# Causal masks of the attention scores: a minimum on VectorE in place of mask matmuls on TensorE

**Profile.** The page is one execution under the profiler, slowest core; times in us unless marked ns, Lnnn a source line. Parts: engine busy times, 40 slices in busy tenths (PEclk is TensorE's granted clock), DMA queues, the critical chain, the costliest instruction groups (busy, mean ns, idle before and its releaser), DMA issues.

```text
span 755.4 us, 11213 instructions
## 1 busy us (share of the span) xinstructions
PE 710.6 (94%) x3522; PEld 417.0 (55%) x3522; DVE 475.5 (63%) x1252; ACT 452.1 (60%) x905; POOL 382.2 (51%) x251
## 2 busy tenths in 40 slices
PE   1857799999999999999999999999999999999996
PEld 1743556656565656556565655556565655555443
DVE  5697656665747566665747665675747565676544
ACT  2545266667666666676666666676666666674452
POOL 1021238284655748373755648383745648373720
PEclk9967599999999999999999999999999999999999
DMA  5173630908154360808063361808063351709023
GB/s 162 36 178 74 137 74 10 204 6 179 32 124 93 71 140 17 201 1 186 25 133 85 78 132 23 195 1 197 13 140 78 87 123 30 174 1 197 22 29 102
DMA packets 42039, 71.57 MB, mean 95 GB/s; under 512 B 6747, under 2 KB 27995, under 8 KB 41980
## 3 DMA queue, kind: packets, MB, share of 16 engines
q1 hardware_dynamic: 35324, 66.00, 37.9%
q0 software_dynamic: 6144, 4.72, 3.8%
q10 hardware_dynamic: 512, 0.13, 0.1%
HBM read 14.17 MB, written 5.65 MB: 26 GB/s over the span
## 4 chain that ended last, share of the span: by engine, by line
PE 87%; DVE 3%; DMA 1%; issue 1%; POOL 0%; ACT 0%; DVEq 0%; ACTq 0%
PE AV L481 20%; PE SM L448 13%; PE ST L463 10%; PE ST L464 9%; PE XB L416 8%; PE XB L490 4%; PE XB L526 4%; PE XB L426 3%; PE XB L371 3%; PE XB L373 2%; PE XB L372 2%; PE XB L510 2%; PE ST L469 2%; DVE silu_work L1135 1%; PE XB L435 1%; PE XB L517 1%
## 5 line engine op out<-in xcount | busy, mean ns | idle before, releaser
L1289 POOL TENSOR_TENSOR prob_sums<-prob_sums,probs 128x1024 f32<-128x1024 f32 (+3 forms) x105 | 199.7, 1902 | 84.5 <-ACT probs L787 68.3
L982 DVE CUSTOM_DVE_ANT_0 SM<-SM,causal_of_max 128x128 f32<-128x128 f32 (+3 forms) x256 | 126.9, 497 | 79.1 <-PE SM L448 75.8
L448 PE MATMUL SM<-KM,QM 96*128 96x512 f32 (+3 forms) x384 | 169.3, 447 | 5.0 <-DVE row_max L982 2.5
L787 ACT ACTIVATE probs<-ST 128x512 f32<-128x512 f32 (+3 forms) x320 | 131.8, 460 | 60.4 <-PE ST L469 45.9
L463 PE MATMUL ST<-cross 128*128 128x512 f32 (+3 forms) x384 | 139.2, 369 | 2.2 <-DMA QM<-minus_max_row 1.4
L985 DVE TENSOR_REDUCE row_max_halves<-SM 128x1 f32<-128x512 f32 x128 | 88.4, 691 | 70.7 <-PE SM L448 68.1
L464 PE MATMUL ST<-QM,KM 97*128 97x512 f32 (+3 forms) x384 | 131.4, 348 | 0.0
L448 PEld LDWEIGHTS SM<-KM,QM 96*128 96x128 f32 x384 | 73.0, 191 | 104.0 <-issue 43.9
L463 PEld LDWEIGHTS ST<-cross 128*128 128x128 f32 x384 | 73.5, 191 | 40.2 <-issue 25.0
L1275 POOL DMA_INDIRECT residual_and_experts<-expert_rows,slot_token_pair x32 | 51.5, 1610 | 79.6 <-DMA residual_and_experts<-expert_rows,slot_token_pair 71.9
L1255 POOL TENSOR_TENSOR qk_lo<-qk,qk_hi 128x1024 f32<-128x1024 f32 x32 | 75.9, 2374 | 22.8 <-ACT qk_hi L718 22.8
(11 more groups left out here) (149 smaller groups left out, 1106.0 us busy)
## 6 DMA issues: line engine op xcount, KB each, us to landing
cross<-qk_hi SPq DMA_DIRECT2D x64, 256.0 KB, 5.4
cross<-qk_lo SPq DMA_DIRECT2D x64, 256.0 KB, 6.6
KM<-qk_hi SPq DMA_DIRECT2D x32, 256.0 KB, 4.2
QM<-qk_hi SPq DMA_DIRECT2D x32, 256.0 KB, 5.2
w_gate_up<-in_gup SPq DMA_DIRECT2D x16, 192.0 KB
w_raw<-in_w SPq DMA_DIRECT2D x16, 128.0 KB
w_down<-in_dwn SPq DMA_DIRECT2D x16, 96.0 KB
token_table<-attn_out_T SPq DMA_DIRECT2D x1, 1280.0 KB, 6.0
```

The source lines that it names most:

```text
L448: mm(SM[:, g % 2, 0:w], QM[b][0:MROW, a, ib * P:(ib + 1) * P], KM[b][0:MROW, a, j0:j0 + w], start=True, stop=True).then_inc(S["max_scores" ...
L787: fn(probs(s, i)[:, a, :], ST[:, a, 0:w], ACT.Exp).then_inc(S["probs_ready"], 1)
L982: v.tensor_tensor_reduce(SM[:, g % 2, 0:w], SM[:, g % 2, 0:w], causal[:, CH - w:CH], 1.0, NEG, ALU.add, ALU.max, o).then_inc(S["max_taken" ...
L1289: g_.tensor_tensor(sums, sums, probs(s, i), ALU.add).then_inc(S["sums_added"], 1)
```

**Old kernel.**

- median of 3 runs: 759.47 us (757.97 to 760.6)
- profiled execution: 757.22 us, span 755.4 us
- granted TensorE clock, mean: 0.972 of full speed
- PE busy: 710.6 us (94%), 3522 matmuls
- DVE busy: 475.5 us (63%)
- ACT busy: 452.1 us (60%)
- POOL busy: 382.2 us (51%)

**Task.**

```python
q = _rmsnorm((x @ Wq).reshape(B, T, H, D), q_rms_w)   # B=2, T=1024, H=16, D=64
k = _rmsnorm((x @ Wk).reshape(B, T, H, D), k_rms_w)
gate = softplus(einsum('bthd,hd->bht', k, u_n) / sqrt(D))
bias = -dist * omega_eff * gate
bias = where(causal, bias, -inf)
scores = einsum('bihd,bjhd->bhij', q, k) / sqrt(D) + bias
attn = softmax(scores, axis=-1)
y = einsum('bhij,bjhd->bihd', attn, v).reshape(B, T, H * D)
out = x + y @ Wproj + ffn(xn)      # ffn: 32 experts, top 8, capacity 128, hidden 96
```

**Modification.** The two matmuls that add a constant mask to the diagonal block of ST (identity times a block of 0 and -1e30) go. VectorE instead takes the minimum of that block, both heads in one instruction, with a constant bound (1e30 where the key is visible, -1e30 where it is not), and this releases the exponentials of both heads. It stands in VectorE's queue behind the first maximum of the chunk's turn and ahead of all else in it.

```diff
+DVE_MASKS = (0, 1, 2, 3, 8, 9, 10, 11)
...
+        bound = sb("causal_bound", [P, P])
...
-                last = mm(o, KM[b][0:MROW + 1, a, keys], QM[b][0:MROW + 1, a, q0:q0 + w], start=False, stop=not diag)
+                last = mm(o, KM[b][0:MROW + 1, a, keys], QM[b][0:MROW + 1, a, q0:q0 + w], start=False, stop=not diag or i in DVE_MASKS)
                 if not diag:
                     last.then_inc(S["scores"], 1)
+                elif i in DVE_MASKS:
+                    last.then_inc(S["bare_scores"], 1)
                 elif a == 1:
                     for h in range(2):
                         mm(ST[:, h, 0:P], ident_b, mask_kq, start=False, stop=True).then_inc(S["scores"], 1)
...
+            def mask_scores(s, i):
+
+                k = len(DVE_MASKS) * s + DVE_MASKS.index(i) + 1
+                dve.wait_ge(S["bare_scores"], 2 * k)
+                v.tensor_tensor(ST[:, :, 0:P], ST[:, :, 0:P], bound[:, :].unsqueeze(1).to_broadcast([P, 2, P]), ALU.min
+                                ).then_inc(S["scores"], 2)
...
+            v.tensor_scalar(bound[:, :], masks[:, P:2 * P], 2.0, -NEG, ALU.mult, ALU.add)
...
                     for g in maxima[0:1]:
                         max_chunk(s + 1, g)
+                    if i in DVE_MASKS:
+                        mask_scores(s, i)
```

More of the change, by code:

```diff
@@ L237, in layer @@
             "bias_ready", "bias_rows_0", "bias_rows_1",
-            "max_scores", "max_taken", "max_ready", "mrow_ready", "mrow_in", "scores", "probs_ready",
+            "max_scores", "max_taken", "max_ready", "mrow_ready", "mrow_in", "bare_scores", "scores", "probs_ready",
             "pv_done", "sums_added", "sum_ln", "sum_inv", "y_ready", "proj_added",
```

**Forecast.** TensorE was taken to bound the kernel, busy 94% of the span. Per stage 1.7 us lost against 1.0 gained, 0.7 us in some fifteen stages, about +10 us, less a few from later slack: 766 us, range 749 to 780.

**Effect.** The kernel now needs 5.3% more time.

The changed kernel takes 797.26 us (796.16 to 804.55), against 759.0 us in the runs of the kernel before taken with it. The medians lie 38 us apart; the ratio estimated from all these runs is 1.0526, 95% interval 1.0498 to 1.0554. The forecast was 766 us, within 749 to 780.

The account below looks back on a forecast made before the run.

Parts of the forecast that it names:

- The gain from TensorE: Dropped mask matmuls free at most about 0.13 us of TensorE per diagonal chunk, eight a stage, 1.0 us a stage.
- The loss at i=3: At i=3 the minimum queues behind VectorE's addition and maximum, so the scores of i=4 start about 1.0 us later.
- The losses at i=8 and i=9: There the minimum stands ahead of maxima that TensorE already waits for through SM's two buffers; charged 0.4 and 0.3 us.
- slack of 1 to 2 us hides it: At i=0, 1, 10 and 11 TensorE's other work (values, projections, experts) hides the wait for the minimum; no loss charged.
- The sum over stages: 1.7 us lost against 1.0 gained, 0.7 us in each of some fifteen stages, about +10 us.
- later slack gives a few back: After the sum of about +10 us, later slack returns a few us of it.
- The strongest way to the other side: TensorE's existing waits for VectorE absorb the lost time at i=3, 8 and 9; about 748 us; faster by over 0.3%: 0.27.
- 16 us for the matmuls alone: Mask matmuls' time over sixteen stages at 1.0 us each; 743 us if nothing else moved.

**Why the prediction was wrong.**

The direction was right and the size was not: 766 us was forecast, 7 us more, and 797 us measured, 38 us more.

**Main cause.** The minimum is a new link between scores and exponential, in the queue of an engine with other work in a fixed order. Since each head has one bank of ST, the PSUM tile of the scores, TensorE's next scores wait behind it, and so does the rest of VectorE's queue while the minimum waits for the scores. A stage has twelve chunks of scores, i=0 to 11, eight of them masked. In the middle of the kernel each stage grew by 1.91 us. That is 0.78 us gained by dropping the mask matmuls (with no mask at all a stage took 41.53 us against 42.31), 0.35 us lost to VectorE's load (a stand-in of equal length that nothing waits for: 41.88 us), and 2.34 us lost to the link (the changed kernel: 44.22 us), of which 1.00 us at i=3 and about 0.4, 0.3 and 0.4 us at i=1, 8 and 10. Fifteen stages make about 29 of the 38 us. With the minimum in the chunks i=3 and i=8 alone the kernel took 791 us, with it in the six others alone 773 us.

**The gain from TensorE** was put at 0.13 us in each of eight chunks, 1.0 us a stage. The size is right in six of them, 0.12 to 0.13 us. At i=3 and i=8 it is 0.01 and 0.04 us, because TensorE waits there for others, and a stage gains 0.78 us. The two chunks for which a loss was forecast were thus credited with a gain that a waiting engine cannot have.

**The loss at i=3** was put at 1.0 us from the queue (maximum, minimum, exponential, scores). Measured: the step grew from 1.82 to 2.81 us, and TensorE waits 0.96 us. With the maximum moved behind the minimum 0.65 us of it came back. This step of the forecast was right, in its size and in its mechanism.

**The losses at i=8 and i=9** were put at 0.4 and 0.3 us, and those at i=0, 1, 10 and 11 at none; i=2 was left out. Against the run with no mask they were 0.66 us at i=8, none at i=9, 0.38 and 0.42 us at i=1 and i=10, and 0.14 us at i=2. All losses of a stage were put at 1.7 us and came to 2.69. This is the step that failed within the stage. At i=8, 0.33 us is VectorE's load; the other 0.33 us is time by which the minimum starts later than a free operation would, because it waits for the last scores, and by which the row maxima behind it come later. At i=1 and i=10, "slack of 1 to 2 us hides it" was read from TensorE's work in between alone. What decides is when the minimum gets its turn. At i=1 it stands behind two casts and a copy, at i=10 behind the gate's small operations. The timeline of the changed kernel at i=1 and 2:

```profile
448.79 1.09 ACT L792 ACTIVATE prob_sums<-ST 128x512 f32<-128x512 f32 x2 [0.84 <-DVE ST L1000]
...
449.90 1.20 ACT L740 ACTIVATE KM<-XB 32x512 fp32r<-32x512 f32 x2
...
451.34 0.69 DVE L974 COPY attn_out_T<-XB 128x512 f32<-128x512 f32 x1 [0.71 <-ACT KM L740]
...
452.24 0.43 DVE L1000 TENSOR_TENSOR ST<-ST,causal_bound 128x256 f32<-128x256 f32 x1 [0.21 <-DVE attn_out_T L974]
...
452.79 0.87 ACT L792 ACTIVATE probs<-ST 128x384 f32<-128x384 f32 x2 [1.69 <-DVE ST L1000]
453.34 0.39 PE L466 MATMUL ST<-cross 128*128 128x256 f32 x1 [0.19 <-ACT probs L792]
```

The scores of i=1 were finished by about 450.5. The exponential of i=0 had waited 0.84 us for its own minimum, so ScalarE's casts behind it came late (in one stage read in both kernels they ended 1.44 us after the first scores of i=1, against 0.85 before). The copy waited for these casts, the minimum for the copy, ScalarE again for the minimum, and TensorE for ScalarE. So part of what i=0 costs shows at i=1, and the two engines wait for each other by turns, which no sum over one engine shows.

**The sum over stages** was 0.7 us net for each of fifteen, 10 us, with "later slack gives a few back", for which no row was given. It was 1.91 us, which is 18 of the 31 us between forecast and result, and no slack gave anything back: steps i=4 to 7 together kept their length, 17.50 and 17.54 us. In the profiled executions 10 of the 39 us lie outside these fifteen times 1.91: 2.8 us before the first scores, about 5 us from the last stage on, and single longer stages. The forecast had no term for these, nor for the granted clock, which fell to 0.50, 1.2 GHz, in some of these places. After the wait of 1.48 us at the start of the last stage the clock was 0.50 from 752 to 756, where the kernel before had 1.00, and from that stage to the end it averaged 0.85 against 0.98, in 44.1 us against 39.2. How those 4.9 us divide between the clock and the waits themselves was not measured apart; the missing clock from 750 to 758 is worth at most about 3.4 us, an estimate from the granted clock of 0.50 to 0.74 there, if TensorE set the pace all along. Of the 2.8 us before the first scores, 1.2 us was there when the row maxima began (59.5 us against 58.3), and the rest came in a stretch (60 to 75 us) in which the clock was 0.50 against 0.77. The cause of that is open. The three other runs with a minimum had 0.77 there too and started their first scores at 91.2 to 91.5 us, against 92.8 in this execution and 90.0 before.

**The strongest way to the other side**, 748 us by absorbed waits, would have needed that TensorE's waits for VectorE hide the minimum. Even with no mask at all the kernel took 746 us. The forecast's own 16 us for the matmuls alone would have made 743 us there; the other 5 us were given no reason.

**What to carry to other kernels.**

Before moving a small operation to an engine that looks idle, ask for its place in that engine's queue and who can't go on until it is done: here 0.43 us of work at 66% load cost 1.0 us where it stood behind a maximum, and nothing where TensorE had enough other work and the queue was free. Credit the engine that is relieved only in the steps where it is the limit; where it already waits, the relief is zero. With one buffer between producer and consumer an added link can be paid in full, as at i=3, and an operation that waits for its input also holds up what stands behind it in its queue, as the row maxima at i=8. A new wait of TensorE may be paid again in clock.

**What the runs showed of the hardware.**

A VectorE operation with two SBUF operands was stretched beside GpSimd's: a 128x256 minimum in SBUF took up to 2.26 us, but at most 0.43 us where no GpSimd addition or subtraction ran at the same time, and one of 1.91 us ended 0.27 us after a GpSimd operation on SBUF did. With one of its operands in PSUM it took 0.42 to 0.47 us, and as a reduction of one SBUF operand 0.38 to 0.42 us, beside the same GpSimd work. By the Trainium skill, "SBUF — State Buffer", section "Who interferes with whom", a VectorE instruction with two SBUF inputs contends with a GpSimd instruction that reads SBUF and one with at most one SBUF input outside the two-port modes does not; the three forms measured here agree.

TensorE's clock fell after short waits, and not each time. In the changed kernel the clock was 0.50 at 527 to 529 after a step i=8 in which TensorE ran eight matmuls of two columns and waited 0.56 us for a row maximum; that stage took 45.7 us against 44.2. In eleven other stages the same step passed with a mean clock of 1.00 over the stage. What made the difference is open. Windows of the changed kernel over that dip:

```profile
523.00:525.00 2.00, 1.92 (x13) 1.16 (x9) 1.71 (x4) 1.47 (x3) 1.87 (x2) 1.00 0.00 0
525.00:527.00 2.00, 1.53 (x5) 1.43 (x6) 1.51 (x4) 0.67 (x1) 1.74 (x1) 0.67 0.00 0
527.00:529.00 2.00, 2.00 (x7) 0.51 (x5) 1.06 (x3) 0.61 (x2) 0.00 (x0) 0.50 0.00 0
529.00:531.00 2.00, 2.00 (x14) 1.37 (x14) 0.69 (x1) 0.55 (x3) 1.60 (x1) 0.98 0.00 0
```

Busy time alone doesn't show it, since matmuls at half the clock count as longer: TensorE's busy sum rose from 710.6 to 715.9 us though it ran 256 matmuls fewer.
